# Replicating source terms one group earlier in ScalarE's order, loops of twelve groups in place of six, and six identity multiplications ahead of each spreading

### What is the reference?

```python
h = (x @ W).reshape(n, HEADS, C)                 # 4 heads of 64
a_src = jnp.einsum('nhc,hc->nh', h, att_src)
a_dst = jnp.einsum('nhc,hc->nh', h, att_dst)
logits = leaky(a_src[src] + a_dst[dst])          # 50000 edges and one loop per node
seg_max = jax.ops.segment_max(logits, dst, num_segments=n)
ex = jnp.exp(logits - seg_max[dst])
denom = jax.ops.segment_sum(ex, dst, num_segments=n)
msgs = (ex / (denom[dst] + 1e-16))[:, :, None] * h[src]
out = relu(jax.ops.segment_sum(msgs, dst, num_segments=n) + bias)
```

### What does the change do?

ScalarE's order within a step: the replication for group m+2 moves from behind the exponentials to the step's head. The ring of steps holds twelve groups instead of six, so it goes 3 rounds, and 8 groups stand unrolled behind it. VectorE and TensorE load a group's numbers once in three groups instead of every group; the span and the redo flag become one number, 1 or 2. Ahead of each spreading, TensorE multiplies the identity by itself six times into the first 128 columns of `Z`, after the wait for the minima and before the wait for the replicated terms; the spreading writes these columns again.

```diff
+ROUND = 12
...
-            plan = sb(st, "plan", [1, NG * 4], I32)
+            plan = sb(st, "plan", [1, NG * 2], I32)
+            plan_pe = sb(st, "plan_pe", [1, NG], I32)
...
-                ring(eng, SLOTS3, NG - 2, step, SLOTS6)
+                ring(eng, SLOTS3, NG - 2, step, ROUND)
...
                 def step(m, c, i):
+                    x, s, r = at(m, c, i, 2, SLOTS6)
+                    if there(x):
+                        replicate(x, s, r, at(m, c, i, 2, 2)[1])
                     x, s, r = at(m, c, i, 2, SLOTS3)
                     if there(x):
                         distances(x, s, r, at(m, c, i, 2, 2)[1])
...
                         select(g, s)
                         weigh(g, s, at(m, c, i, -1, SLOTS6)[1])
-                    x, s, r = at(m, c, i, 2, SLOTS6)
-                    if there(x):
-                        replicate(x, s, r, at(m, c, i, 2, 2)[1])
...
                 def spread(x, s2):
 
-                    pe.wait_ge(s_rep, x + 1)
                     if late(x, 1):
                         pe.wait_ge(s_red, x)
+                    for k in range(6):
+                        pe.matmul(Z[:, 0:P], ident[:], ident[:], start=True, stop=True)
+                    pe.wait_ge(s_rep, x + 1)
...
-                def turn_maxima(x, s6):
-                    pe.load([spans[s6], redo], plan[0:1, bass.ds(x * 4 + 1, 2)])
-                    many = pe.snap(redo, min_val=1, max_val=2)
+                def odd(r):
+                    return pe.snap(odds[r % SLOTS6], min_val=1, max_val=2)
+
+                def turn_maxima(x, r):
+                    if r % 3 == 0:
+                        n = min(3, NG - x) if isinstance(x, int) else 3
+                        pe.load(odds[r % SLOTS6:r % SLOTS6 + n], plan_pe[0:1, bass.ds(x, n)])
+                    many = odd(r)
...
                 done(dve.tensor_copy(pl[:, :, 0], ra[:, :, 0]), wait=False)
-                done(dve.tensor_copy(pl[:, :, 1], ra[:, :, 2]), wait=False)
-                done(dve.tensor_scalar(pl[:, :, 2], down[:], 1.0, None, ALU.add))
+                done(dve.tensor_scalar(plan_pe[:], ra[:, :, 2], 2.0, None, ALU.is_ge))
+                done(dve.tensor_tensor(plan_pe[:], plan_pe[:], down[:], ALU.max))
+                done(dve.tensor_scalar(plan_pe[:], plan_pe[:], 1.0, None, ALU.add))
+                done(dve.tensor_copy(pl[:, :, 1], plan_pe[:]))
...
-                def seek(x, s, s2, s6):
-
-                    dve.load([lows[s6], spans[s6], redos[s6]], plan[0:1, bass.ds(x * 4, 3)])
-                    many = redo_of(s6)
+                def seek(x, s, s2, r):
+
+                    if r % 3 == 0:
+                        n = min(3, NG - x) if isinstance(x, int) else 3
+                        dve.load([h for k in range(n) for h in (lows[r + k], odds[(r + k) % SLOTS6])],
+                                 plan[0:1, bass.ds(x * 2, n * 2)])
+                    many = odd(r)
```

More of the change, by code:

```diff
@@ L1349, in at @@
             def at(m, c, i, shift, slots):
-                return m + shift, (c + shift) % slots, i * (SLOTS6 // slots) + (c + shift) // slots
+                return m + shift, (c + shift) % slots, i * (ROUND // slots) + (c + shift) // slots
             def there(g):
@@ L1363, in run @@
                 for m in range(first, SLOTS3):
-                    step(m, m % SLOTS6, m // SLOTS6)
-                ring(eng, SLOTS3, NG - 2, step, SLOTS6)
+                    step(m, m % ROUND, m // ROUND)
+                ring(eng, SLOTS3, NG - 2, step, ROUND)
                 for m in range(NG - 2, last):
-                    step(m, m % SLOTS6, m // SLOTS6)
+                    step(m, m % ROUND, m // ROUND)
             @block.gpsimd
@@ L1471, in _ @@
                 turned = pe.alloc_register("pe_turned")
-                spans = [pe.alloc_register(f"pe_spans{k}") for k in range(SLOTS6)]
-                redo = pe.alloc_register("pe_redo")
+                odds = [pe.alloc_register(f"pe_odd{k}") for k in range(SLOTS6)]
                 for r in (gave, extra, turned):
@@ L1499, in turn_maxima, with give_am @@
                             pe.reg_add(turned, turned, 1)
-                def give_am(g, s, s2, s6):
-                    many = pe.snap(spans[s6], min_val=1, max_val=NT)
+                def give_am(g, s, s2, r):
+                    many = odd(r)
                     pe.wait_ge(s_amw, g + 1)
@@ L1518, in give_am, with sum_group @@
                             pe.reg_add(gave, gave, 1)
-                def sum_group(g, s, s6):
-                    many = pe.snap(spans[s6], min_val=1, max_val=NT)
+                def sum_group(g, s, s6, r):
+                    many = odd(r)
                     pe.wait_ge(s_exg, g + 1)
@@ L1537, in step @@
                     if there(g):
-                        sum_group(g, s, at(m, c, i, -2, SLOTS6)[1])
+                        sum_group(g, s, at(m, c, i, -2, SLOTS6)[1], (c - 2) % ROUND)
                     g, s, r = at(m, c, i, -1, SLOTS3)
                     if there(g):
-                        give_am(g, s, at(m, c, i, -1, 2)[1], at(m, c, i, -1, SLOTS6)[1])
+                        give_am(g, s, at(m, c, i, -1, 2)[1], (c - 1) % ROUND)
                     if there(m + 1):
-                        turn_maxima(m + 1, at(m, c, i, 1, SLOTS6)[1])
+                        turn_maxima(m + 1, (c + 1) % ROUND)
                     if there(m + 2):
@@ L1574, in _ @@
                 done(dve.tensor_tensor(down[:], down[:], of_sub[0:1, :, 6], ALU.max))
-                pl, ra = (t[:].rearrange("p (g f) -> p g f", f=4) for t in (plan, ranges))
+                pl, ra = (t[:].rearrange("p (g f) -> p g f", f=f) for t, f in ((plan, 2), (ranges, 4)))
                 done(dve.tensor_copy(pl[:, :, 0], ra[:, :, 0]), wait=False)
-                done(dve.tensor_copy(pl[:, :, 1], ra[:, :, 2]), wait=False)
-                done(dve.tensor_scalar(pl[:, :, 2], down[:], 1.0, None, ALU.add))
+                done(dve.tensor_scalar(plan_pe[:], ra[:, :, 2], 2.0, None, ALU.is_ge))
+                done(dve.tensor_tensor(plan_pe[:], plan_pe[:], down[:], ALU.max))
+                done(dve.tensor_scalar(plan_pe[:], plan_pe[:], 1.0, None, ALU.add))
+                done(dve.tensor_copy(pl[:, :, 1], plan_pe[:]))
                 done(dve.tensor_single_scalar(lim[:, :, 0], first, 5, ALU.arith_shift_right))
@@ L1605, in _, with low_of, odd @@
                 shrunk = dve.alloc_register("dve_shrunk")
[L1606 to L1616, removed]
+                lows = [dve.alloc_register(f"dve_low{k}") for k in range(ROUND)]
+                odds = [dve.alloc_register(f"dve_odd{k}") for k in range(SLOTS6)]
+                def low_of(r):
+                    return dve.snap(lows[r], min_val=0, max_val=NT - 1)
+                def odd(r):
+                    return dve.snap(odds[r % SLOTS6], min_val=1, max_val=2)
                 for r in (gave, extra, sought, turned, redone, shrunk):
@@ L1679, in seek @@
                     with dve.If(many > 1):
-                        lo = low_of(s6)
+                        lo = low_of(r)
                         w = dve.snap(redone)
@@ L1705, in merge @@
                 def merge(m, c, i):
-                    many = redo_of(c)
+                    many = odd(c)
                     lo = low_of(c)
@@ L1710, in merge @@
                         flying = [(m + d, (c + d) % SLOTS3) for d in (-3, -2) if there(m + d)]
-                        los = [low_of((c + d) % SLOTS6) for d in (-3, -2) if there(m + d)]
+                        los = [low_of((c + d) % ROUND) for d in (-3, -2) if there(m + d)]
                         w = dve.snap(shrunk)
@@ L1741, in merge, with window_am @@
                         raise_top(AM, AH, lo, m, half).then_inc(s_mg, 1)
-                def window_am(g, s, s6):
-                    many = spans_of(s6)
-                    lo = low_of(s6)
+                def window_am(g, s, r):
+                    many = odd(r)
+                    lo = low_of(r)
                     ws = Done(dve, s_as, g * 6)
@@ L1789, in logits, with weigh @@
                     dve.tensor_tensor(lgv, lrv[:, :, 0:HEADS], lrv[:, :, HEADS:AH], ALU.subtract).then_inc(s_lg, 1)
-                def weigh(g, s, s6):
-                    many = spans_of(s6)
+                def weigh(g, s, s6, r):
+                    many = odd(r)
                     dve.wait_ge(s_ex, g + 1)
@@ L1810, in weigh, with add @@
                             dve.reg_add(extra, extra, 1)
-                def add(g, s, s6):
-                    lo = low_of(s6)
+                def add(g, s, r):
+                    lo = low_of(r)
                     dve.wait_ge(s_mm, g + 1)
@@ L1832, in step @@
                     if there(before):
-                        window_am(before, at(m, c, i, -1, SLOTS3)[1], at(m, c, i, -1, SLOTS6)[1])
+                        window_am(before, at(m, c, i, -1, SLOTS3)[1], (c - 1) % ROUND)
                     if there(after):
```

(6 more changed lines are left out.)

### What did one profiled run look like?

How to read it: one execution, slowest core, us unless ns; L and a number is a source line. 1 busy time by engine, 2 the same in 40 slices (tenths; PEclk the granted TensorE clock), 3 DMA queues, 4 the chain that set the end, 5 groups by cost and what they waited for, 6 DMA issues and landing times. The chain is left out here.

```text
span 2193.6 us, 29471 instructions
## 1 busy us (share of the span) xinstructions
PE 1304.4 (59%) x6300; PEld 1073.1 (49%) x6301; DVE 1098.3 (50%) x3338; ACT 543.2 (25%) x1474; POOL 886.2 (40%) x1059
## 2 busy tenths in 40 slices
PE   1653556565562637999910347667667766109993
PEld 0222444354441626888810236556556655109993
DVE  4885121212124173333346757767776777762225
ACT  0210000000000242222200125445545554403441
POOL 0006777777771002222254057766666661000000
PEclk9876867768765558999965677787787878659997
DMA  2003333333333801111122145544444541010001
GB/s 83 24 29 95 105 105 105 104 105 105 105 104 121 287 13 45 57 57 57 55 71 61 44 141 152 147 142 136 139 137 134 146 137 55 1 48 0 0 0 59
DMA packets 102302, 192.52 MB, mean 88 GB/s; under 512 B 19455, under 2 KB 56314, under 8 KB 102175
## 3 DMA queue, kind: packets, MB, share of 16 engines
q0 software_dynamic: 42816, 117.78, 19.1%
q1 hardware_dynamic: 47038, 56.81, 8.2%
q10 hardware_dynamic: 12320, 16.78, 2.2%
HBM read 168.43 MB, written 22.85 MB: 87 GB/s over the span
## 5 line engine op out<-in xcount | busy, mean ns | idle before, releaser
L447 PE MATMUL banks<-G,S 128*128 128x257 f32 (+1 forms) x1568 | 497.0, 486 | 247.1 <-DMA G<-t_neigh,src_i 192.3
L447 PEld LDWEIGHTS banks<-G,S 128*128 128x128 f32 x1568 | 387.4, 254 | 346.7 <-issue 181.4
L419 POOL DMA_INDIRECT G<-t_neigh,src_i x392 | 373.4, 953 | 289.1 <-ACTq L459 169.9
L419 POOL DMA_INDIRECT G<-t_gat,src_i x392 | 373.1, 952 | 224.5 <-issue 109.7
L1484 PE MATMUL banks<-ident,a_rep 128*128 128x128 f32 x784 | 164.9, 396 | 154.2 <-ACT a_rep L1432 154.2
L455 DVE SCALAR_TENSOR_TENSOR acc<-banks,turn_low,acc 128x257 f32 (+1 forms) x98 | 47.7, 487 | 375.5 <-PE banks L447 369.5
L1484 PEld LDWEIGHTS banks<-ident,a_rep 128*128 128x128 f32 x784 | 152.0, 298 | 158.8 <-ACT a_rep L1432 142.0
L166 ACT ACTIVATE rstd<-rstd 128x25 f32<-128x25 f32 x6 | 1.4, 225 | 694.3 <-DVE rstd L159 694.3
L2046 POOL COPY xin_g<-XN 128x256 f32 (+1 forms) x25 | 9.9, 397 | 301.4 <-PE banks L2063 164.8
L964 POOL COPY ti<-token 128x1 int32 x58 | 10.6, 183 | 283.4 <-DVE xT_f L1057 142.6
L1033 ACT ACTIVATE hT_f<-banks,B1T 128x128 f32<-128x128 f32 x232 | 72.7, 364 | 202.5 <-PE banks L984 202.5
(11 more groups left out here) (332 smaller groups left out, 2024.1 us busy)
## 6 DMA issues: line engine op xcount, KB each, us to landing
W<-in_L_ffn_w ACTq DMA_DIRECT2D x2, 8192.0 KB, 38.6
srow<-t_slot SPq DMA_DIRECT2D x49, 256.0 KB, 3.9
drowb<-t_rel SPq DMA_DIRECT2D x49, 256.0 KB, 3.4
t_moe<-yout SPq DMA_DIRECT2D x58, 128.0 KB, 1.8
G<-t_neigh,src_i POOLq DMA_INDIRECT x392, 2.7
G<-t_gat,src_i POOLq DMA_INDIRECT x392, 2.9
t_gat<-HL SPq DMA_DIRECT2D x25, 130.0 KB, 1.9
t_neigh<-HS SPq DMA_DIRECT2D x25, 128.0 KB, 1.7
```

The lines of the kernel that those rows point to most:

```text
L419: pool.indirect_dma_start(into[s][:, k * pitch:k * pitch + width], None, table, bass.IndirectOffsetOnAxis(ap=src_i[:, g * GT + k:g * GT + ...
L447: mm = pe.matmul(bank[:, 0:width], S[:, k * P:(k + 1) * P], rows_[:, k * width:(k + 1) * width], start=(k == 0), stop=(k == GT - 1))
```

### What were the times without the change?

| what | value |
|---|---|
| time, median of 3 runs | 2197.26 us (2196.95 to 2200.08) |
| the profiled execution: own time, span | 2195.82 us, 2193.6 us |
| VectorE (DVE) busy, whole span | 1098.3 us (50%) |
| TensorE (PE) busy, whole span | 1304.4 us (59%) |
| GpSimd (POOL) busy, whole span | 886.2 us (40%) |
| ScalarE (ACT) busy, whole span | 543.2 us (25%) |
| stretch 1500 to 1600 us, inside the attention's edge loop: DVE, PE, POOL, ACT busy | 74.16, 68.90, 66.33, 51.88 us |
| granted TensorE clock in that stretch | 0.80 |

### What did the forecast say?

The prediction took VectorE, idled by its own sequencer, to set the pace, with gathers bounding the gain. Loads 24, turns 16 and TensorE's waits 5 us sum to 45, less 5 is 40 us: 2157 us, range 2138 to 2180 us.

### Did it help?

The edit saved 1.8% of the run time.

| what | before | after |
|---|---|---|
| time, median | 2197.11 us (2195.34 to 2200.08) | 2157.55 us (2156.93 to 2159.51) |
| ratio | | 0.982, 95% interval 0.9803 to 0.9837 |
| the profiled execution's span | 2193.6 us | 2157.3 us |
| VectorE, TensorE, GpSimd busy, whole span | 1098.3, 1304.4, 886.2 us | 1099.2, 1328.0, 884.1 us |
| the same, 1500 to 1600 us | 74.16, 68.90, 66.33 us | 76.51, 77.36, 70.82 us |

The account below looks back on a forecast made before the run.

Parts of the forecast that it names:

- Early replication and the products: TensorE spreads at its faster speed before the weighted rows are ready; small waits go, some 5 us.
- VectorE sets the pace, and its idle time is its own: Attention's edge loop: VectorE's own sequencer idles it, 48.0 us ahead of the search for minima, 24.0 us at loop turns.
- Loads: VectorE's gap ahead of the search for minima: two loads in three go, 0.5 us per group, about 24 us over 47 groups.
- Turns of the loop: Loops of twelve turn back 2 times instead of 6, saving 4 VectorE gaps of 4 us, 16 us.
- longer loads: Taken back from the gain: 5 us, together with exponentials standing behind a replication that waits for its gather.
- The gathers as a floor of 10.0 us a step: Eight gathers make 10.0 us per group against steps of about 10.8 us, so ordinary steps give at most about 40 us.
- The other side: Six products, some 2.8 us per group, hold up summing; 1.0 us in each of 47 steps eats the gain; slower 0.07.

### Why was the prediction right?

The forecast was 2157 us with 2138 to 2180 us as the range, and 2157.55 us were measured. The main cause of the 40 us is VectorE's own sequencer: fewer registers loaded and fewer turns of the loop. With these alone, so with replication left late and no identity products, the kernel took 2159.84 us, a ratio of 0.9817 to the kernel before, against 0.982 for all of the change. Early replication and the products add nothing that can be measured on top. The sum came out closer than its parts: the loads gave about 3 us less than forecast and the turns 1 us more, and each of these was measured to within 3 or 4 us only. So the mechanism was right, and the agreement within 1 us is partly luck.

- **VectorE sets the pace, and its idle time is its own.** Right. Its busy time over the span stayed at 1099 us (1098.3 before), while the gap ahead of the search for minima fell from 48.0 to 30.6 us and that at the loop's turn from 24.0 to 7.7 us between 1300 and 1780 us.
- **Loads, forecast at 24 us.** Right, a little too high. About 21 us were measured, in two parts. Fusing two flags into one, which shortens the load from three registers to two, took 11.7 us off the kernel before when it was done alone; the forecast did not cost it by itself. Loading once in three groups instead of in each gave another 9 us (0.9862 with a load in each group, 0.982 without). The forecast took two loads of three as gone, 0.5 us a group; the load that stays holds six registers and is longer. The usual gap was 1.22 us with three registers, 0.98 us with two, 0.31 us with none, and with six it was 1.28 to 1.86 us, 1.68 us on average in the loop. So the mean gap from 1300 to 1780 us fell from 1.23 to 0.77 us, 0.47 us a group, or 0.43 us if the three gaps put down to ScalarE are counted in. A third register in a load costs about 0.23 us (48.0 us in 39 gaps before, 40.2 us in 40 with the flags fused), and the load of six about 0.17 us for each register that it has beyond two ((1.68 - 1.00) / 4). The Trainium skill, "Runtime: NRT & Kernel Launch", Instruction fetch mechanics, gives about 200 ns per register for loads even in bulk, of registers that the runtime loads from HBM. The 0.17 to 0.23 us here, loaded from on-chip memory, are near it.
- **Turns of the loop, forecast at 16 us.** Right. Going back from twelve groups to six, with a load in each group, cost 17.2 us (2185.84 against 2168.63 us), and the trace shows six gaps at the turn again, 23.5 us, in place of two, 10.6 us. These are 12.9 us of the 17.2. From weighing to weighing a step with a turn takes 15.0 us in the ring of six and 16.3 us in the ring of twelve, where the others take 10.6 us in both, so whole steps with turns make some 15 us (6 times 4.4 less 2 times 5.7); steps unrolled behind the ring take 10.4 us, and six more of them make another 1 to 2 us. The ring was changed for all engines at once; that the gain is VectorE's is read from its gaps at the turn, ahead of which it waited for nothing that the profile shows. The same section of the Trainium skill says that a taken branch out of the fetched window stalls the engine while the target is fetched; a gap of 4 us with nothing to wait for at each turn agrees, but no run here shows the fetch.
- **Early replication and the products, forecast at 5 us gained and 5 us given back, some of it to longer loads.** Right as a sum, and partly in its reasons. The gain is in the loop: from the first weighing to the last the changed kernel needs 508.95 us, and 515.18 us with both taken out. It is given back ahead of the loop: the first weighing starts 48.0 us into the stage instead of 42.2 us, since ScalarE now waits for the gather of a later group (7.7 us) before it makes the first exponentials. Longer loads were the term above, not this one. The forecast credited early replication and the products together, and early replication had no part in it: with the products kept and replication late the loop needs 507.18 us, the first weighing starts at 42.9 us, and the kernel took 2153.24 us (ratio 0.9811). So the profiled loops put that gain down to the products; in the ratios of whole runs (0.9811, 0.9817 and 0.982) these few us are too small to show.
- **What the forecast did not see: early replication needs the products.** Early replication without them took 2177.73 us, 18 us more than with neither (2159.84 us, same chip). In the profiled executions some 7 us of the 18 are the late start (the first weighing 49.3 us into the stage instead of 42.2 us), and 10 us are in the loop (525.42 against 515.18 us). Early replication takes the spreading away from the front of the sum, TensorE idles about 3 us between them, and in the group shown the granted clock, 1.00 during the spreading, is 0.50 (1.2 of 2.4 GHz) when the sum starts. The sums took 5.3 us on average, 4.1 us with the full change and 4.1 us with neither measure, and VectorE waited for TensorE ahead of the logits 14.2 us (1300 to 1780 us), instead of 3.0 us with the full change and 8.3 us with neither. With the products the pause is 1.6 us on average (67.2 us in 42 times), and 36 of 44 sums took 3.8 to 4.1 us, 7 of 43 without them (the others 5.2 us or more). Since some sums were slow behind 1.9 to 2.2 us with the products, and some fast behind 3.0 to 3.3 us without, the pause's length is not all of it; what else decides is open. That idling lowers TensorE's clock and activity gives it back is in the Trainium skill, "TensorE: Matmul & The Clock Gate", What's actually happening. The full clock while TensorE spreads and the half clock behind the pause agree.
- **The gathers as a floor of 10.0 us a step.** Not tested. The forecast said that eight gathers of 0.95 us with 0.30 us between bound each step. Steps without a load or a turn now take 9.7 to 10.6 us from one weighing to the next, and all steps without a turn fell from 10.98 to 10.45 us on average, so on average they stayed above the floor; GpSimd still waited 27.0 us for TensorE to free buffers, so it was not what bound the stretch as a whole.
- **The other side, six products holding up the sum (2204 us).** It didn't come. The products take 1.60 us at full clock, and TensorE still idles 1.6 us on average ahead of the sum. Even with replication late, where products and spreading stand right ahead of the sum, the kernel took 2153.24 us (0.9811).

### What carries over to other kernels?

When the critical engine's gaps are released by nothing ("issue"), look at what its sequencer does there: here registers loaded per iteration and the turn of the loop were worth nearly all of a 40 us gain, on an engine that was busy for 74 of 100 us in the stretch. Count registers and not loads, and test each part with and without the others: here early replication alone cost 18 us, and the products were worth 16 us on top of it but nothing measurable without it (0.9811 against 0.9817). Work moved earlier on an engine off the path can open a pause behind which its clock is lower for what follows.

### What did the runs show of the hardware?

A third register in a load cost VectorE's sequencer about 0.23 us (1.23 us a gap with three, 1.00 us with two), and a load of two registers 0.67 us in all (0.98 us less 0.31 us with no load). A load of six gave gaps of 1.28 to 1.86 us at different places of the ring, the same in each round; why they differ is open. TensorE's granted clock was 0.50 when the sum began behind a pause of 3.1 us, and 1.00 behind one of 1.8 us (row below, the full change); but other sums were fast behind 3.0 to 3.3 us and slow behind 1.9 to 2.2 us, so no length of pause can be read from these runs as the one that matters.

```profile
1510.40:1514.10 3.70, 3.69 (x20) 3.13 (x20) 2.89 (x17) 2.23 (x6) 2.84 (x3) 1.00 0.42 112
```

A turn of the loop left VectorE idle for 3.5 to 5.4 us over all runs. In the ring of twelve it was 5.3 us twice where every group loads, 3.8 and 3.9 us with the full change, but 4.5 and 5.2 us without the products, where every third group loads too; why is open.
